# Writing out an attention loop on all engines of a fused transformer block

## The diff under test

On each engine the loop over iterations 2 to 6 gives way to a Python loop that emits all eight iterations. Counts and addresses in them become constants. The waits of GpSimd and VectorE that had stood apart in this phase become plain waits. The arithmetic and the order of the work within an iteration stay.

```diff
@@ SyncE; GpSimd, ScalarE, VectorE and TensorE likewise @@
-            attention(0, first=True)
-            attention(1)
-            with sp.Fori(2, ITERS - 1) as i:
-                attention(i, outs=True)
-            attention(ITERS - 1, last=True, outs=True)
+            for i in range(ITERS):
+                attention(i, first=i == 0, last=i == ITERS - 1, outs=i >= KG)
@@ GpSimd, stage_v @@
-                wait_apart(pool, pv_done, pv_count)
+                pool.wait_ge(pv_done, pv_count)
@@ GpSimd, split_max, and the three waits after it likewise @@
-                wait_apart(pool, mx_free, 2 + QT * (m + 1))
+                pool.wait_ge(mx_free, 2 + QT * (m + 1))
...
-                wait_apart(pool, max_chain, 4 * m + 1)
+                pool.wait_ge(max_chain, 4 * m + 1)
@@ GpSimd, before the weights are split @@
-                        wait_apart(pool, w_stored, 32 * (i + 1))
+                        pool.wait_ge(w_stored, 32 * (i + 1))
@@ GpSimd, stage_out @@
-                wait_apart(pool, o_done, 1 + (b + 1) * HALF_OUTS)
-                wait_apart(pool, ao_ready, transposed)
+                pool.wait_ge(o_done, 1 + (b + 1) * HALF_OUTS)
+                pool.wait_ge(ao_ready, transposed)
@@ VectorE, row statistics @@
-                                wait_apart(dve, x2_ready, 2 + i - KG + 1)
+                                dve.wait_ge(x2_ready, 2 + i - KG + 1)
```

More of the change, by code:

```diff
@@ L535, in split_max @@
                 nc.gpsimd.tensor_copy(part[0], nmax[:, s, :]).then_inc(max_chain, 1)
-                wait_apart(pool, max_chain, 4 * m + 1)
+                pool.wait_ge(max_chain, 4 * m + 1)
                 nc.gpsimd.tensor_tensor(r1, nmax[:, s, :], part[0], ALU.subtract).then_inc(max_chain, 1)
-                wait_apart(pool, max_chain, 4 * m + 2)
+                pool.wait_ge(max_chain, 4 * m + 2)
                 nc.gpsimd.tensor_copy(part[1], r1).then_inc(max_chain, 1)
-                wait_apart(pool, max_chain, 4 * m + 3)
+                pool.wait_ge(max_chain, 4 * m + 3)
                 nc.gpsimd.tensor_tensor(r2, r1, part[1], ALU.subtract).then_inc(max_chain, 1)
-                wait_apart(pool, max_chain, 4 * m + 4)
+                pool.wait_ge(max_chain, 4 * m + 4)
                 nc.gpsimd.tensor_copy(part[2], r2).then_inc(nmax_split, 1)
```

## The program it belongs to

```python
mod = (_silu(c) @ wmod).reshape(c.shape[0], 6, 1, -1)
sa, ca, ga, sb, cb, gb = (mod[:, n] for n in range(6))
ga, gb = ...                                  # magnitude at least 0.25, sign kept
h = _layernorm(x) * (1 + ca) + sa
q, k, v = (h @ W.T + bias for ...)            # 16 heads of 8
scores = einsum('bhqd,bhkd->bhqk', q, k) / sqrt(8)
out = einsum('bhqk,bhkd->bhqd', softmax(scores), v)
x = x + ga * (out @ Wo.T + bo)
h = _layernorm(x) * (1 + cb) + sb
weights, indices = top_k(h @ gate_w + gate_b, 2)
x = x + gb * sum_of_two(softmax(weights) * expert(h, indices))   # gelu MLP, 128 -> 512 -> 128
```

## The kernel as it stood

| Quantity | Value |
| --- | --- |
| Median of 3 runs | 1098.2 us |
| Profiled execution, its own time | 1097.05 us |
| Its span in the profile | 1095.2 us |
| Mean granted TensorE clock | 0.896 of full |
| TensorE matmuls busy | 891.3 us (81%) |
| VectorE busy | 854.7 us (78%) |
| ScalarE busy | 728.6 us (67%) |
| GpSimd busy | 336.5 us (31%) |

### Profiler output for the unedited kernel

One profiled execution on the slowest core, in us unless ns is written; L12 is line 12 of the kernel. 1 busy time (PEld: TensorE's weight loads), 2 busy tenths in 40 slices (PEclk: granted clock), 3 DMA queues, 4 the chain that ended last, 5 costly groups with the idle time before them and its releaser, 6 DMA issues.

```text
span 1095.2 us, 24829 instructions
## 1 busy us (share of the span) xinstructions
PE 891.3 (81%) x7543; PEld 371.4 (34%) x7543; DVE 854.7 (78%) x1320; ACT 728.6 (67%) x1393; POOL 336.5 (31%) x673
## 2 busy tenths in 40 slices
PE   4769999999997997997999899999533149999960
PEld 3521222222332232232222223222333037777740
DVE  6888999999997997997899699995565226667645
ACT  2635888888886886886898688888311036666630
POOL 4441431121131021103112012114167714666660
PEclk9867999999998998999999899999755559999985
DMA  3341032112112112113112111201011145666626
GB/s 107 122 138 53 26 109 94 56 56 87 57 63 82 37 52 97 49 37 100 46 52 79 52 48 59 99 31 60 1 42 52 51 134 194 217 216 227 217 72 230
DMA packets 56375, 98.62 MB, mean 90 GB/s; under 512 B 12500, under 2 KB 23567, under 8 KB 56272
## 3 DMA queue, kind: packets, MB, share of 16 engines
q1 hardware_dynamic: 51280, 88.71, 24.6%
q0 software_dynamic: 4992, 8.48, 2.2%
HBM read 54.19 MB, written 44.39 MB: 90 GB/s over the span
## 4 chain that ended last, share of the span: by engine, by line
PE 51%; DVE 15%; issue 12%; ACT 11%; POOL 5%; DMA 3%; SPq 1%; DVEq 1%; ACTq 0%; POOLq 0%
PE psum L1334 20%; PE psum L1303 19%; ACT probs L770 9%; DVE nmax L972 5%; POOL rows_dram L664 4%; PE psum L1486 3%; PE psum L1291 3%; DVE hid_hl L1154 2%; PE psum L1320 2%; ACT hid_hl L819 1%; DVE hid_hl L1152 1%; DVE xuT L1160 1%; DMA rows_dram<-row_buf,pos 1%; PE psum L1498 1%; PE psum L1360 1%
## 5 line engine op out<-in xcount | busy, mean ns | idle before, releaser
L972 DVE TENSOR_REDUCE nmax<-psum 128x1 f32<-128x1024 f32 x512 | 594.3, 1218 | 61.1 <-PE psum L1291 58.3
L770 ACT ACTIVATE probs<-psum 128x512 f32<-128x512 f32 x1024 | 556.0, 594 | 105.9 <-PE psum L1303 99.6
L1303 PE MATMUL psum<-q_stack,k_stack 51*128 51x512 bf16 x1024 | 332.8, 390 | 33.4 <-issue 22.6
L1291 PE MATMUL psum<-k_stack,q_stack 48*128 48x512 bf16 x1024 | 333.8, 396 | 13.9 <-DVE nmax L972 11.2
L1334 PE MATMUL psum<-probs,v_stage 128*32 128x256 f32 x4096 | 333.1, 398 | 0.7
L535 POOL CAST nmax_p<-nmax 128x8 bf16<-128x8 f32 x64 | 12.1, 189 | 475.5 <-DVE nmax L972 475.5
L1334 PEld LDWEIGHTS psum<-probs,v_stage 128*32 128x32 f32 x4096 | 81.6, 108 | 205.7 <-ACT probs L770 147.3
L1303 PEld LDWEIGHTS psum<-q_stack,k_stack 51*128 51x128 bf16 x1024 | 68.1, 93 | 236.1 <-ACT probs L770 171.9
L673 POOL DMA_INDIRECT y_dram<-y_rows,unit_to x92 | 98.9, 1075 | 91.4 <-DVE y_rows L1172 69.5
L1154 DVE TENSOR_TENSOR hid_hl<-hid,hid_hl 128x512 fp32r<-128x512 f32 x92 | 64.7, 703 | 56.2 <-ACT hid_hl L819 54.6
L1486 PE MATMUL psum<-xuT,w1u 128*128 128x512 f32 x276 | 73.8, 419 | 12.9 <-DVE xuT L1160 7.3
(11 more groups left out here) (176 smaller groups left out, 740.1 us busy)
## 6 DMA issues: line engine op xcount, KB each, us to landing
rows_dram<-no_rows SPq DMA_DIRECT2D x65, 260.0 KB, 2.1
w1u<-w_dram SPq DMA_DIRECT2D x23, 514.0 KB, 4.2
w2u<-w_dram SPq DMA_DIRECT2D x23, 512.5 KB, 5.0
xu<-rows_dram SPq DMA_DIRECT2D x23, 260.0 KB
w_dram<-w_parts SPq DMA_DIRECT2D x8, 514.0 KB, 3.5
w_dram<-w_parts SPq DMA_DIRECT2D x8, 512.5 KB, 5.1
w_raw<-in_L_ffn_W SPq DMA_DIRECT2D x16, 256.0 KB, 3.2
y_in<-y_dram SPq DMA_DIRECT2D x8, 512.0 KB, 8.0
```

Source lines behind the costliest of these rows:

```text
L770: nc.scalar.activation(probs[:, kt % RING, half * 512:(half + 1) * 512], st_bank(s, j), ACT.Exp, scale=SCALE).then_inc(exp_done, 1)
L972: nc.vector.tensor_reduce(nmax[:, s, qt:qt + 1], bank(mx_bank((s - AHEAD) % SLOTS, qt), 2), AX.X, ALU.max, negate=True).then_inc(mx_free, 1)
L1291: ins = mm(bank(at + half), q_stack[rows_of(s, 0, ROWS), place(s), qt * P:(qt + 1) * P], k_stack[rows_of(s, 0, ROWS), place(s), half * 512 ...
L1303: mm(st_bank(s, j), k_stack[rows_of(s, 0, KROWS), place(s), kt * P:(kt + 1) * P], q_stack[rows_of(s, 0, KROWS), place(s), half * 512:(half ...
```

## Timing with the edit

The kernel now needs 3.0% less time.

The kernel after takes 1065.88 us (median of 4 runs, 1062.64 to 1067.05) against 1098.12 us before (4 runs, 1097.23 to 1098.26): ratio 0.9703, 95% interval 0.9681 to 0.9725, or 32.2 us less (30.2 to 35.0 us by the interval). Its profiled execution, the fastest of the four, took 1062.64 us, with a span of 1060.9 us.

A forecast was written before the change was run, and what follows sets the result against it. The prediction took VectorE to bound a straight attention pass at about 82 us, with TensorE stopped at the loop's jumps. Removing four jumps at 6.8 us each saves 27 us, giving 1071 us, range 1066 to 1077 us.

The forecast's parts named there:

- The cause: Attention loop: each of four jumps back idles TensorE about 5.6 us, 22.6 us in all, and slows its matmuls afterwards.
- Nothing for the other engines' jumps, registers and separate waits: Attention: GpSimd's, VectorE's and ScalarE's jumps lie under TensorE's stop, waits sit on mostly waiting engines; nothing added.
- The straight code could starve: Rival, attention: written-out code stalls TensorE for instructions, eight stops of 7.55 us, about 1128 us; slower given 0.03.
- The size of a jump: Attention loop: a pass with a jump less a straight pass, 88.8 - 82 = 6.8 us, four give 27 us.
- upper bound for a jump: Attention loop: 88.80 us less the 81.25 us stretch from iteration 1, 7.55 us per jump, 30.2 us for four.
- The 82 us: Full straight attention iteration, taken as bound by VectorE: 78.0 us of maxima plus about 4 us of its other work.
- The 78 us: VectorE in a straight attention iteration: 64 maxima of 1218 ns are 78.0 us.

## Review

### Why the prediction was right in its cause and short by five microseconds

**The cause stands.** The forecast was that each of the loop's four jumps stops TensorE for about 5.6 us and slows it afterwards, and that this is what the change removes. It is: with the loop put back on TensorE alone the kernel took 1099.85 us (before: 1097.67 us on that chip, after: 1065.88 us), and with TensorE alone written out and the loop kept on the four others it took 1064.39 us. TensorE's jump is the whole of the gain inside attention, 30.24 us (655.90 to 625.66 us). Of 7.6 us per jump, 5.65 us are the stop (22.6 us in four); the other 1.9 us or so (an estimate, the difference) go with the matmuls behind it, which run at 0.50 to 0.52 of the clock for the first 6 us.

**Nothing for the other engines' jumps, registers and separate waits.** Right. The prediction put nothing for them. With TensorE written out and all of them kept on the other engines the kernel took 1064.39 us (after: 1065.88 us), and with the separate waits alone kept attention took 625.67 us (after: 625.66 us).

**The straight code could starve.** The way to the other side was that eight written-out bodies stall TensorE for instructions, 1128 us. It did not come: TensorE's waits for nothing shown fall from 22.6 us to 0.6 us.

**The size of a jump was too small.** The prediction put a jump at 88.8 - 82 = 6.8 us, a pass with a jump less a straight pass, 27 us for four, and 1071 us in all. The time, 1065.88 us, lies just under its range of 1066 to 1077 us. The step that failed is this term, the price of a jump, on both sides of the minus sign. A straight pass takes 81.59 us, not 82: 4 x 0.41 = 1.6 us. And the fourth jump's pass took 90.38 us, not 88.80: another 1.6 us, since the granted clock behind that jump was still 0.76 in the second 6 us, where it was 1.00 behind the others. With both, 27.2 + 3.2 = 30.4 us, or 7.6 us per jump. With one jump left, two iterations per pass, attention took 7.4 us more than in the kernel after. The prediction's upper bound for a jump, 88.80 - 81.25 = 7.55 us or 30.2 us for four, hits the 30.24 us by luck: its straight pass is 0.34 us too short, 1.4 us in four, its fourth jump is 1.6 us too cheap, and the two nearly cancel.

**The 82 us came from a wrong bound.** The prediction took VectorE as the limit of a straight pass, 78 us of maxima and 4 us of other work. The 78 us are too many already: 64 maxima of 1218 ns count the overlap of neighbouring ones twice, and the profile's row of the maxima before has 594.3 us of busy time in all, 74.3 us per iteration. In the kernel after VectorE is busy for 77.2 us of a pass of 81.59 us with all its work, TensorE for 79.2 us, and on the chain of the kernel after TensorE's three kinds of matmul and ScalarE's exponentials lead (about 54% and 32% of 232 to 320 us), VectorE's maxima have 2.7%. So the sum of one engine's rows came within half a microsecond by luck; the stretch measured in the trace, 81.25 us, was about as close and needed no bound.

**About 2 us more lie outside attention, where the prediction put nothing.** With 30.4 us for the jumps its sum would have been 1067.8 us, inside the range. The medians differ by 32.24 us; attention, read from one execution of each kernel, by 30.24 us. The execution read for the kernel after is the fastest of its four (the others took 1065.64 to 1067.05 us). Attention's first output transpose starts 3.0 us earlier in it than before, and the code ahead of attention is untouched. The granted clock differs there: 0.91 and 1.00 after against 0.78 and 0.84 before, from 20 to 40 and from 40 to 60 us, but 0.61 against 0.67 from 60 to 80 us. That the clock makes the 3.0 us is not shown.

Executions of one kernel differ as much. With TensorE alone written out four of them took 1061.67 to 1067.08 us, the two faster at a mean granted clock of 0.914 and 0.915, the two slower at 0.906 and 0.907. Three kernels whose attention took 625.13, 625.66 and 625.67 us have medians of 1064.39, 1065.88 and 1068.29 us. So no run shows the 2 us to be the change's, and that the median came out 0.12 us under the range and not inside it is luck. Why the clock falls one way or the other ahead of attention stays open.

### What to carry to other kernels

Here a hardware loop whose jump shows as a wait for nothing on the engine that is nearly always busy was paid in full, stop and slow restart together: 7.6 us per jump, four times. Look for such a wait, and write out that engine's loop alone (1064.39 us here), or put two iterations in a body (1074.72 us, with one jump left); the other engines' loops could stay, since their jumps held up nothing. For the worth of it, subtract a straight pass measured in the same trace from a pass with a jump, and look at all the passes, not at the first: the last one here cost 1.6 us more. Even so it is an estimate: four passes of 356.80 us in sum less four of 81.25 us give 31.8 us, and attention won 30.24 us, since the written-out passes took 81.6 us.

### What the runs showed of the hardware

With bodies of one iteration the price of the jump is TensorE's alone: 1064.39 us with the four other loops kept, 1099.85 us with TensorE's alone. Between 360 and 690 us, the instruction queues of the transfer view (packets, MB, share) moved in the kernel before

```profile
q8 instruction: 36, 0.59, 0.7%
```

and in the kernel after

```profile
q8 instruction: 26, 0.43, 0.5%
q14 instruction: 12, 0.10, 0.1%
```

With the loop on TensorE alone it was 35 packets on the first queue and 13 on the second, with TensorE alone written out 26 and 1, and with two iterations in every engine's body 30 and 27. So the first queue carries TensorE's instructions, in blocks of 16 KB, and the second those of the others, in blocks of 8 KB. The others' loop bodies of one iteration are not fetched again while they loop (none before); with bodies of two 16 blocks come on that queue from 400 to 540 us, the second time round, so some of these are. TensorE's is fetched in every pass, 10 blocks in each pass that has a jump against 6 or 7 in a straight one. Around the jump at 334.25 us one block starts between 333.5 and 334 us, TensorE loads one set of weights at 336.44 us, the next block starts between 336.5 and 337 us, and the first matmul comes at 339.48 us. That the stop is the time of these two blocks in turn fits, and that a body twice as long stops for about as long (6.14 us) fits too, but no run took the fetch away while it kept TensorE's jump, so this part is argued and not shown.

The Trainium skill, Advanced Engine Details and Errata, section ISA Cache, gives 32 KB for the instructions of an engine, 128 KB on TensorE, in cache lines of 16 KB, 256 instructions, and says that there are only two lines. On TensorE's queue the trace agrees with the size of a line (0.59 MB in 36 packets). Two lines would be too few for TensorE's body of over 1,600 instructions (808 matmuls and 804 weight loads in a pass), and that it is fetched anew in each pass fits them; 128 KB would hold the 6 or 7 blocks of a straight pass, so by that size it need not be, and why it is stays open. The same page, section Control Flow Timing, gives about 108 ns for a compare-and-branch. No run here shows that figure: VectorE's jumps leave no listed gap, and TensorE's four jumps in the kernel before stopped it for 5.48 to 5.85 us, so for a body of this length the measurement decides.
